# A transformer layer on eight cores: another schedule of products, weight splits and loads over the ticks

## The diff under test

Only the tables differ. The load of the first expert (pair 3) moves from tick -2 to tick 12, and its splits (weights 6 and 7) from tick 9 to ticks 13 and 14; most later loads and splits move too. GpSimd takes the low parts of ten weights in place of nine, others among them. `ot 0` moves from tick 29 to 33, `ot 4` from 72 to 73. The evacuations of `LATE` jobs are others, the score and value ticks of some units move by one, 17 idle matmuls stand in place of 19, and the gate's split, the bias, the residual sums and the second layer's keys have other ticks.

```diff
@@ -74,30 +74,30 @@

-S_START = (0, 9, 17, 25, 43, 54, 63, 71)
-T_START = (14, 22, 30, 41, 58, 66, 75, 84)
+S_START = (0, 9, 17, 25, 43, 53, 63, 71)
+T_START = (14, 22, 30, 40, 58, 66, 75, 84)
 BOTH_HALVES = (0, 1)
 WARM_UP = 20
-WARM_AFTER = {-19: 6, -5: 1, -2: 1, 6: 4, 7: 1, 14: 1, 17: 1, 19: 2, 20: 1, 21: 1}
+WARM_AFTER = {-19: 6, -5: 1, 5: 1, 8: 1, 9: 1, 11: 1, 13: 1, 15: 3, 18: 1, 20: 1}
 S_AT = {start + i: 8 * m + i for m, start in enumerate(S_START) for i in range(HALF)}
 T_AT = {start + i: 8 * m + i for m, start in enumerate(T_START) for i in range(HALF)}

 JOBS_AT = {
-    -19: [("xt", 0)], -6: [("k1", 0)], -4: [("k1", 1)], -3: [("q1", 0), ("q1", 1), ("foldb", 0), ("xt", 1)],
-    -2: [("fold", 0)], -1: [("k1", 2), ("k1", 3)], 1: [("v1", 0)], 2: [("q1", 2)], 3: [("q1", 3)], 5: [("v1", 1)],
-    9: [("mt", 0)], 11: [("k2", 0), ("k2", 1)], 17: [("mt", 1)], 25: [("mt", 2)], 27: [("hd", 0)], 29: [("ot", 0)],
-    32: [("hd", 1)], 34: [("mt", 3), ("k2", 2), ("ot", 1)], 36: [("q2", 0)], 37: [("v2", 0)],
-    39: [("k2", 3), ("q2", 1)], 46: [("hd", 2)], 49: [("ot", 2)], 55: [("mt", 4), ("hd", 3)], 56: [("ot", 3)],
-    58: [("q2", 2)], 60: [("q2", 3)], 61: [("v2", 1)], 62: [("mt", 5)], 70: [("hd", 4)], 71: [("mt", 6)],
-    72: [("ot", 4)], 76: [("hd", 5)], 78: [("ot", 5)], 80: [("mt", 7), ("wo", 0)], 87: [("ht", 0), ("hd", 6)],
+    -19: [("xt", 0)], -4: [("k1", 0), ("k1", 1), ("q1", 0), ("q1", 1)], -3: [("xt", 1), ("fold", 0)],
+    -2: [("k1", 2), ("foldb", 0)], -1: [("k1", 3)], 1: [("v1", 0)], 3: [("q1", 2)], 4: [("q1", 3)], 6: [("v1", 1)],
+    10: [("mt", 0)], 11: [("k2", 0)], 12: [("k2", 1)], 17: [("mt", 1)], 25: [("mt", 2)], 27: [("hd", 0)],
+    32: [("hd", 1)], 33: [("ot", 0)], 34: [("k2", 2), ("ot", 1), ("mt", 3)], 35: [("q2", 0)], 36: [("q2", 1)],
+    37: [("k2", 3)], 41: [("v2", 0)], 46: [("hd", 2)], 49: [("ot", 2)], 54: [("hd", 3)], 55: [("mt", 4)],
+    56: [("v2", 1), ("ot", 3)], 58: [("q2", 2)], 60: [("q2", 3)], 61: [("mt", 5)], 70: [("hd", 4)], 72: [("mt", 6)],
+    73: [("ot", 4)], 76: [("hd", 5)], 78: [("ot", 5)], 80: [("mt", 7), ("wo", 0)], 87: [("ht", 0), ("hd", 6)],
     90: [("w1", 0), ("ot", 6)], 91: [("gate", 0), ("w1", 1)],
     92: [("w1", 2), ("gt", 0), ("w2", 0), ("w1", 3), ("w2", 1), ("w1", 4), ("hd", 7), ("w2", 2), ("ot", 7),
          ("w2", 3)],
     93: [("w1", 5), ("wt", 0), ("wo", 1)], 95: [("bw", 0)], 96: [("w1", 6)],
-    97: [("w2", 4), ("w1", 7), ("w2", 5), ("ht", 1), ("w2", 6), ("w2", 7), ("gate", 1), ("w1", 8), ("gt", 1), ("w1", 9),
-         ("w1", 10), ("w2", 8), ("w1", 11), ("wt", 1), ("w2", 9)],
+    97: [("w2", 4), ("w1", 7), ("w2", 5), ("ht", 1), ("w2", 6), ("w2", 7), ("gate", 1), ("w1", 8), ("gt", 1),
+         ("w1", 9), ("w1", 10), ("w2", 8), ("w1", 11), ("wt", 1), ("w2", 9)],
     98: [("bw", 1)],
     99: [("w1", 12), ("w2", 10), ("w1", 13), ("w2", 11), ("w1", 14), ("w2", 12), ("w1", 15), ("w2", 13)],
     100: [("w2", 14)], 101: [("w2", 15)],
@@ -105,34 +105,34 @@
 JOBS = [(t, name, number) for t in sorted(JOBS_AT) for name, number in JOBS_AT[t]]

 VALUES_AT = {
-    23: [0, 1], 30: [2, 3], 35: [4], 42: [5], 48: [6], 52: [7], 64: [8], 68: [9], 74: [10, 11], 83: [12], 85: [13],
-    88: [14], 92: [15],
+    22: [0, 1], 30: [2, 3], 35: [4], 42: [5], 48: [6], 51: [7], 62: [8], 68: [9], 73: [10], 74: [11], 83: [12],
+    85: [13], 88: [14], 92: [15],
 }


 WEIGHTS = [("att", n) for n in (WQ1, WK1, WV1, WK2, WV2, WO2)] + [(m, e) for e in range(E) for m in ("up", "down")]
 ATT_PAIRS = 3
 EARLY_SPLITS = 2
-POOL_SPLITS = {2, 3, 5, 6, 7, 9, 11, 18, 19}
+POOL_SPLITS = {2, 3, 5, 7, 8, 9, 10, 14, 16, 18}
 LOWS_LATER = 1
 SPLITS_AT = {
-    -19: [2], -1: [3], 8: [4, 5], 9: [6, 7], 15: [8, 9], 20: [10], 21: [11], 27: [12], 29: [13], 32: [14], 36: [15],
-    37: [16], 43: [17], 48: [18], 58: [19], 60: [20], 66: [21],
+    -15: [2], -1: [3], 8: [4, 5], 13: [6], 14: [7], 15: [8], 18: [9], 22: [10], 24: [11], 27: [12], 29: [13],
+    34: [14, 15], 38: [16], 41: [17], 57: [18], 61: [19], 66: [20], 70: [21],
 }
-LOADS_AT = {-2: [3], 4: [4], 14: [5], 23: [6], 31: [7], 32: [8], 39: [9], 43: [10]}
-
-LN1_STATS, LN1_NORM = -6, -2
-CTX_SPLIT = (2, 3)
-CTX_LOAD, GATE_SPLIT, B2_REST = -2, 10, 10
-FOLDED_BIAS = 10
-KEYS_FILL = (32, 48)
-RESIDUAL = (22, 31)
-LN2_VAR, LN2_NORM = (82, 95), (83, 97)
+LOADS_AT = {12: [3], 14: [4], 15: [5], 23: [6], 26: [7], 35: [8], 37: [9], 48: [10]}
+
+LN1_STATS, LN1_NORM = -6, -4
+CTX_SPLIT = (3, 7)
+CTX_LOAD, GATE_SPLIT, B2_REST = -1, 14, 15
+FOLDED_BIAS = 15
+KEYS_FILL = (32, 54)
+RESIDUAL = (26, 35)
+LN2_VAR, LN2_NORM = (82, 95), (84, 96)

 LATE = {
-    ("bw", 0), ("bw", 1), ("foldb", 0), ("hd", 2), ("hd", 6), ("k1", 0), ("k1", 3), ("k2", 0), ("k2", 1), ("mt", 3),
-    ("ot", 2), ("ot", 4), ("ot", 6), ("q1", 1), ("q1", 2), ("q2", 3), ("v1", 0), ("v1", 1), ("v2", 0), ("w2", 9),
-    ("w2", 13), ("wo", 0), ("xt", 1),
+    ("bw", 0), ("bw", 1), ("fold", 0), ("foldb", 0), ("hd", 0), ("hd", 1), ("hd", 3), ("hd", 4), ("k1", 3), ("k2", 1),
+    ("k2", 3), ("mt", 5), ("ot", 2), ("ot", 6), ("q1", 2), ("q2", 1), ("v1", 0), ("v2", 0), ("w2", 9), ("w2", 13),
+    ("wo", 1),
 }
 FREE_TICK = max(S_AT) + 1
 TICKS = range(min(JOBS_AT), max(JOBS_AT) + 2)
```

## What the kernel has to compute

```
x = x + mha2(mha1(ln(x), causal), ctx, ctx)   # 16 heads of 16, D = 256, S = 256
x = x + ffn(ln(x))                            # 8 experts, top 2 by the raw gate score

mha: softmax((xq Wq + bq)(xk Wk + bk)^T / 4) (xv Wv + bv) Wo + bo
ffn: sum over e of w[n,e] * (relu(x W1[e] + b1[e]) W2[e] + b2[e])
```

## Baseline

| | before |
|---|---|
| time, median of 3 runs | 161.4 us (160.91 to 161.76) |
| the profiled execution's own time | 161.39 us |
| its span on the slowest core (core 6) | 159.7 us |
| spans of the 8 cores | 156.7 to 159.7 us |
| mean granted clock of TensorE, by core | 0.997 to 1.000 |
| busy: TensorE, its weight loads, VectorE, ScalarE, GpSimd | 146.9, 128.2, 108.2, 92.7, 70.1 us |
| 23 to 34 us: TensorE, VectorE | 10.02, 10.40 of 11 us |
| 34 to 46 us: TensorE, VectorE | 10.76, 10.42 of 12 us |
| 100 to 134 us: TensorE | 34.00 of 34 us |

### One profiled run, no edit

One profiled execution on the slowest core, in us unless ns is written; L12 is line 12 of the kernel. 1 busy time (PEld: TensorE's weight loads), 2 busy tenths in 40 slices (PEclk: granted clock), 3 DMA queues, 4 the chain that ended last, 5 costly groups with the idle time before them and its releaser, 6 DMA issues.

```text
span 159.7 us, 3414 instructions; the slowest of 8 cores (156.7 to 159.7 us)
## 1 busy us (share of the span) xinstructions
PE 146.9 (92%) x1227; PEld 128.2 (80%) x1227; DVE 108.2 (68%) x327; ACT 92.7 (58%) x186; POOL 70.1 (44%) x88
## 2 busy tenths in 40 slices
PE   6959869888999999979999999999999999999992
PEld 5739668676877887758968775789999999989991
DVE  4466438989979857997898756314855965972444
ACT  7464233456767887736696666786343534736430
POOL 8686954686795942531200001034433430843410
PEclk9999999999999999999999999999999999999998
DMA  3893889965405637651410000000000001000001
GB/s 86 199 297 104 254 258 309 268 213 140 145 15 168 189 116 254 194 165 44 150 54 0 2 4 4 0 0 4 0 0 4 2 0 66 0 4 0 4 0 66
DMA packets 15340, 15.10 MB, mean 95 GB/s; under 512 B 1787, under 2 KB 14427, under 8 KB 15323
## 3 DMA queue, kind: packets, MB, share of 16 engines
q1 hardware_dynamic: 14811, 14.03, 30.3%
q10 hardware_dynamic: 512, 0.85, 1.6%
HBM read 7.98 MB, written 0.52 MB: 53 GB/s over the span
## 4 chain that ended last, share of the span: by engine, by line
PE 54%; DVE 16%; DMA 7%; issue 6%; ACT 6%; POOL 5%; SPq 2%; ACTq 1%; POOLq 1%; DVEq 0%
PE g_bank L899 15%; PE s_bank L1068 8%; PE o_bank L1102 8%; PE t_bank L1081 7%; PE s_bank L899 6%; DMA prob<-in_watt 4%; PE g_bank L909 3%; DMA stack_k<-w_down 3%; DVE mx L716 3%; POOL prob L525 2%; SPq L366 2%; DVE s_bank L723 2%; POOL staging_q L530 2%; DVE sums L813 1%; DVE s_bank L720 1%
## 5 line engine op out<-in xcount | busy, mean ns | idle before, releaser
L556 ACT ACTIVATE prob<-t_bank 128x384 f32<-128x384 f32 (+1 forms) x64 | 32.4, 543 | 12.5 <-PE t_bank L1081 9.4
L1068 PE MATMUL s_bank<-stack_k,stack_q 128*128 128x256 f32 x128 | 28.7, 311 | 3.3 <-DVE mx L723 1.6
L1068 PEld LDWEIGHTS s_bank<-stack_k,stack_q 128*128 128x128 f32 x128 | 19.6, 189 | 9.5 <-DVE mx L723 3.3
L1081 PE MATMUL t_bank<-stack_q,stack_k 128*128 128x256 f32 x128 | 26.1, 292 | 0.0
L716 DVE TENSOR_REDUCE mx<-s_bank 128x2 f32<-128x512 f32 x32 | 20.9, 686 | 2.2 <-PE s_bank L1068 2.0
L530 POOL TENSOR_TENSOR staging_q<-raw_own,staging_q 128x512 fp32r<-128x512 f32 x10 | 12.9, 1292 | 18.7 <-ACT staging_q L632 18.6
L1081 PEld LDWEIGHTS t_bank<-stack_q,stack_k 128*128 128x128 f32 x128 | 19.2, 189 | 2.0 <-ACT prob L556 1.4
L525 POOL TENSOR_SCALAR_AFFINE_SELECT prob<-prob 128x256 f32<-128x256 f32 x32 | 14.0, 453 | 10.9 <-ACT prob L556 10.8
L899 PE MATMUL g_bank<-act_t,w_up 128*128 128x256 f32 x132 | 17.6, 284 | 0.0
L899 PEld LDWEIGHTS g_bank<-act_t,w_up 128*128 128x128 f32 x132 | 16.5, 191 | 0.4 <-issue 0.4
L723 DVE CUSTOM_DVE_ANT_0 s_bank<-s_bank,cst 128x256 f32<-128x256 f32 x32 | 14.9, 465 | 0.0
(11 more groups left out here) (156 smaller groups left out, 284.4 us busy)
## 6 DMA issues: line engine op xcount, KB each, us to landing
stack_k<-w_down SPq DMA_DIRECT2D x24, 128.0 KB, 2.7
sums<-in_w SPq DMA_DIRECT2D x4, 512.0 KB, 3.5
raw_own<-in_w SPq DMA_DIRECT2D x4, 512.0 KB, 3.9
prob<-in_watt SPq DMA_DIRECT2D x3, 512.0 KB, 7.0
stack_q<-staging_q SPq DMA_DIRECT2D x12, 128.0 KB, 2.1
stack_q<-staging_q ACTq DMA_DIRECT2D x3, 256.0 KB, 4.5
stack_q<-staging_q SPq DMA_DIRECT2D x3, 256.0 KB, 4.6
x_in<-in_x SPq DMA_DIRECT2D x2, 256.0 KB, 4.5
```

The source lines that it names most:

```text
L556: nc.scalar.activation(prob[:, h % HALF, low:], t_bank[n % 2][:, low:], ACT.Exp, scale=HD ** -0.5) \
L1068: return nc.tensor.matmul(s_bank[g % 2][:, c * S:(c + 1) * S], stack_q[q][:, at(h), c * P:(c + 1) * P], stack_k[q][:, at(h), h % 2, :], st ...
L1081: return nc.tensor.matmul(t_bank[n % 2][:, col:col + S], stack_k[u % B][:, at(h), h % 2, c * P:(c + 1) * P], stack_q[u % B][:, at(h), :], ...
```

## Timing with the edit

Slower: a run takes 2.9% more time than it did.

| | before | after |
|---|---|---|
| time, median | 161.46 us | 165.95 us |
| ratio, 95% interval | | 1.0291 (1.0248 to 1.0335) |
| span of the profiled execution, slowest core | 159.7 us | 164.3 us (core 7) |
| spans of the 8 cores | 156.7 to 159.7 us | 160.0 to 164.3 us |
| mean granted clock of TensorE, by core | 0.997 to 1.000 | 0.979 to 1.000 |

The change made the kernel 2.9% slower (the ratio is not the quotient of the two medians). Executions in which one die is slowed, and those over 1.5% longer than the shortest of their kernel, are left out of every median, ratio and mean span unless they are named, so a median can be of two or three runs.

A forecast was written before the change was run, and what follows sets the result against it. From about 57 us TensorE is full; ahead of that keys' DMA, VectorE's row maxima and GpSimd's masks set the pace. Gains of 0.2, 0.6, 0.3 and 0.2 us less 0.3 lost sum to 1.0 us: 160.4 us, range 158.7 to 162.0.

The forecast's parts named there:

- Both halves of unit 0's keys side by side: Before the first scores: the idle matmul between the key halves goes, so the second product comes sooner; 0.2 us gained.
- Splits of the first expert behind the second layer's keys: ScalarE, around 34 us: the second layer's key evacuation no longer waits behind these splits; about 0.6 of 1.06 us back.
- VectorE relieved of one low part: First half of the masked units: VectorE does one low part of 0.69 us less; 0.3 us counted as gained.
- GpSimd's splits among the masks: First eight masks: three GpSimd splits of 1.28 us among them, and first values a tick sooner; 0.3 us lost.
- The later ticks and the second transpositions: The later ticks and the move of the second transpositions: together put at 0.2 us gained.
- The other side: Masked units: GpSimd's splits delay masks 1.28 us twice, TensorE stalls; about 162.3 us; slower by over 0.5% given 0.17.

## Review

### Why the prediction was wrong

A gain to 160.4 us was forecast; the kernel took 165.95 us, 2.9% more than before.

The main cause is in the ticks ahead of the first scores, which the forecast treated as a gain of 0.2 us. There the layer norm of the second sequence had moved ahead of the low parts of unit 0's keys on VectorE, and the folded bias away from its place behind the query products. The kernel before with these early ticks alone changed took 1.24% more (interval 0.8 to 1.68%), 21 of 32 core runs below full clock. The changed kernel with the early ticks alone put back took 163.40 us, 0.89% more than before. So 2.0 of the 2.9 points hang on the early ticks; the two parts taken singly make 2.1 points, and the rest appears only when both are changed. With the norm alone moved one tick later, the mean span of the cores fell from 162.4 to 161.1 us (four executions), 1.3 of the 2.2 us that all early ticks put back return, so more than half is the norm's place. The time itself, 163.84 to 166.71 us in these four, is set by the one slowest core and does not show it as clearly.

How it costs: the norm on VectorE waits 0.90 us for the reciprocal root from GpSimd, the key low part behind it holds one of the three PSUM banks of these products, and the second query product waits 0.85 us for that bank. The query copies go out 0.9 us later, beside a 512 KB load, and the last lands 6.59 us after its issue where none took over 4.7 us before. ScalarE, which issues the copies, comes to its part of the next key product only behind them, and TensorE waits 2.21 us for that. That the load stretched the copy was not tried apart, but the traces of all nine kernels bear it out: where the load left 1.7 us or more behind the last query copy (48 cores), the slowest copy took 4.5 to 4.8 us; where it left 0.1 to 0.3 us behind it (11 cores), 4.4 to 5.4 us; where it left with it or ahead of it (13 cores), 5.7 to 7.5 us. The last two groups are the three kernels with the norm at its new tick; with the norm one tick later every core is in the first group again. On the slowest core the scores start at 25.03 us, 2.5 us later than on the core that was slowest before. TensorE, busy 1.79 of the 4 us from 18 to 22 us, then had half its clock to about 29 us, over the first scores: twelve products took 2.76 us in place of 1.59. After the change 24 of 32 core runs were below full clock, with a mean span of 162.9 us against 160.8 us for the others; before, 9 of 96 on one chip and 10 of 56 on another. A kernel's time is its slowest core, so a fall on a few cores suffices. The Trainium skill, page "TensorE: Matmul & The Clock Gate", section "What's actually happening", says that the array runs at 2.4 or 1.2 GHz by how busy it has lately been. The trace agrees: the granted clock falls from 1.00 to 0.50 behind the stretch with 1.79 of 4 us busy. The page "DMA: Bandwidth & Descriptors" of the Trainium skill, section "Queues, rings and completion order", says that the queues of ScalarE and SyncE share the same 16 engines and take turns by packets. The copy of 6.59 us beside the load agrees with it.

Point by point:

- Both halves of unit 0's keys side by side, 0.2 us gained: the key copies did go out 0.18 us sooner (14.35 against 14.53 us). The step that failed is that this product "leads to the stack copies for which the first scores wait". That was so in the trace of before, where the first scores wait for the keys' copies on every core, but the queries' copies followed close behind (all landed by 21.9 us on the slowest core, 0.6 us ahead of its scores) and now took their place: they left 0.9 us later and held the scores. The forecast never named the norm's new tick nor that of the folded bias.
- Splits of the first expert behind the second layer's keys, 0.6 us back: they did move behind (keys at 37.46, split at 38.69 us). But with the early ticks put back the first shifted scores came 12.99 us after the first scores, against 12.94 before (median of the cores): nothing came back. TensorE's waits for row maxima, all taken together, were 1.2 to 2.2 us a core before and 1.7 to 2.2 us so.
- VectorE relieved of one low part, 0.3 us gained: none is seen. With the early ticks put back the first values, though set a tick sooner, came 21.3 us after the first scores, against 21.0 us before (median of the cores).
- GpSimd's splits among the masks, 0.3 us lost: TensorE waited 0.6 us for masks, at the values of tick 30. The place was off, and there was more: the small copy of the second row maxima held TensorE another 0.3 to 1.1 us on most cores.
- The later ticks and the second transpositions, 0.2 us gained: with the early ticks put back, the rest cost 0.9%. The values of tick 35 came 34.8 us after the first scores in place of 33.1 (median of the cores), and the end of the span kept that distance (138.7 in place of 136.9 us). Ahead of the second layer's first scores TensorE stood 0.5 to 2.1 us on five cores for nothing that the profile names, before 0.3 us on one. But for that, "From about 57 us to the end TensorE is full and its work stays the same" held (97.9 of 101 us busy before, from 57 to 158 us).
- The other side was put at 162.3 us, by masks, which is beyond the end of the forecast's own range, 162.0 us; two delays of 1.28 us less the gains of 1.3 us would make 162.7. With the first residual sum earlier and one low part off GpSimd (early ticks as before), the wait for masks went and the kernel took 164.99 us, 1.6% more than the kernel before beside it, with a new wait of 2.4 us on VectorE. With the first expert loaded and split early again, the wait for the small copy went and it took 164.26 us, 1.2% more. Neither alone holds the 0.9%; which piece of the rest it is stays open.

Two further expectations on the clock missed as well. Eight idle matmuls in the gap behind the fold kept the clock full in 19 of 24 core runs, and the mean span fell from 162.4 to 161.5 us, but the time stayed at 165.57 us, as single cores lost the clock in the wait for the query copies. The norm a tick later together with idle matmuls in its gap gave the mean span of the norm alone (160.8 us) and 165.26 us. Whether a fall of the clock over the fold, ahead of the scores, costs much is open: these means say little, but with the norm alone moved the cores below full clock were 1.1 us longer than the others. The runs do not divide the early loss cleanly between the late start and the clock. Filling the gap with idle matmuls, which leaves the query copies late, returned 0.8 of the 2.2 us of mean span (162.37 to 161.53 us). By cores at full clock the start and order cost 0.6 us (160.8 against 160.2 us with the early ticks put back), but these are only eight core runs, and the three of them in the profiled execution were cores on which the load left behind the last query copy.

### What to carry to other kernels

When the first link of a chain is made earlier, look for what stood just behind it; and go through every moved item of a schedule, above all a short operation on an in-order engine that waits for another engine, since everything behind it waits too. Here idle matmuls in a gap ahead of a burst gave back 0.8 us of mean span, though hardly any of the time (165.57 us), so the place of a filler is part of the schedule. Look also at which loads will leave beside a copy that the next step waits for. In a kernel of eight cores compare the spread over the cores, not only the mean: one late core in eight is the time.

### What the runs showed of the hardware

- The granted clock fell behind gaps of about 2 us on some cores and not on others: with 1.89 us of idle time ahead of the third key product one core (0) fell to 0.50 and another (2) kept 1.00 in the same execution. With the norm a tick later all eight cores had one gap of 2.0 us ahead of the fold, and three of them fell to 0.50 behind it. Before, with an idle matmul and a gap of 0.37 us in that place and one of 1.26 us ahead of the scores on the slowest core, no core of the profiled execution had a mean below 0.997.
- The slowest of three 256 KB copies within the core took 4.5 to 4.8 us where a 512 KB load left 1.7 us or more behind the last of them (48 cores of six kernels), and 5.7 to 7.5 us where the load left with it or ahead of it (13 cores of three).
- At half clock a score pair's matmul took up to 552 ns, at full clock 282 ns in the median.
